# A graph network on one core: constants of two stages in PSUM, the edge payload ordered ahead of the table's filling, the adjacency windows written out, two residual sums moved to VectorE

**Profiler page.** How to read it: one execution, slowest core, us unless ns; L and a number is a source line. 1 busy time by engine, 2 the same in 40 slices (tenths; PEclk the granted TensorE clock), 3 DMA queues, 4 the chain that set the end, 5 groups by cost and what they waited for, 6 DMA issues and landing times.

```text
span 2420.3 us, 50282 instructions
## 1 busy us (share of the span) xinstructions
PE 1801.7 (74%) x12717; PEld 1218.1 (50%) x12797; DVE 1685.5 (70%) x4031; ACT 1197.0 (49%) x2058; POOL 1789.4 (74%) x1733
## 2 busy tenths in 40 slices
PE   0620888888886999999977777777777777777774
PEld 0620444444443555555555556555656555555553
DVE  8998877778777354212357777777777777777776
ACT  3103888788885101000155555555555555555552
POOL 1787777777777777777777777777777777777773
PEclk7555999999998999999967776777676777777675
DMA  9111101111111111111122222222222222222235
GB/s 279 28 28 55 24 19 25 29 25 28 25 29 38 26 30 29 26 29 28 27 72 63 61 62 64 61 64 61 62 63 61 62 60 63 63 61 63 61 58 35
DMA packets 148914, 124.00 MB, mean 51 GB/s; under 512 B 95712, under 2 KB 133840, under 8 KB 148821
## 3 DMA queue, kind: packets, MB, share of 16 engines
q0 software_dynamic: 55184, 73.72, 12.7%
q1 hardware_dynamic: 90420, 48.47, 7.8%
q10 hardware_dynamic: 3216, 0.82, 0.1%
HBM read 91.51 MB, written 31.37 MB: 51 GB/s over the span
## 4 chain that ended last, share of the span: by engine, by line
PE 29%; POOL 25%; issue 23%; DVE 10%; DVEq 5%; DMA 3%; SPq 2%; ACT 1%; POOLq 0%; ACTq 0%
POOL adj L396 20%; PE ps L1060 8%; PE ps L1094 6%; PE ps L1099 6%; POOL table_e L365 4%; DVEq L228 3%; DVE arena L587 3%; PE ps L1249 2%; SPq L291 2%; DMA adj<-table_q,adj 2%; PE ps L1252 2%; POOL adj L373 1%; PE ps L1140 1%; PE ps L1139 1%; DVE arena L598 1%
## 5 line engine op out<-in xcount | busy, mean ns | idle before, releaser
L396 POOL DMA_INDIRECT adj<-table_q,adj x856 | 870.7, 1017 | 281.4 <-issue 267.8
L365 POOL DMA_INDIRECT table_e<-payload,edge_at x806 | 848.5, 1053 | 304.6 <-issue 245.1
L1060 PE MATMUL ps<-arena 128*128 128x288 bf16 (+1 forms) x1911 | 431.9, 352 | 184.1 <-DVE arena L587 160.0
L1249 PE MATMUL ps<-adj 68*128 68x256 f32 x856 | 395.1, 554 | 203.0 <-issue 125.1
L1060 PEld LDWEIGHTS ps<-arena 128*128 128x128 bf16 x1960 | 209.3, 141 | 376.5 <-DVE arena L587 234.6
L783 DVE TENSOR_TENSOR adj<-ps,adj 128x512 f32<-128x512 f32 x214 | 148.0, 692 | 232.3 <-DMA adj<-table_q,adj 126.1
L1252 PEld LDWEIGHTS ps<-adj 128*128 128x128 bf16 x2568 | 250.3, 126 | 108.9 <-issue 60.0
L1252 PE MATMUL ps<-adj 128*128 x2568 | 296.2, 271 | 0.0
L587 DVE TENSOR_SCALAR arena<-arena 128x800 bf16<-128x800 int16 x588 | 242.6, 443 | 68.2 <-PE ps L1060 41.6
L1249 PEld LDWEIGHTS ps<-adj 68*128 68x128 f32 x856 | 173.0, 251 | 232.1 <-issue 206.3
L1000 ACT ACTIVATE adj<-adj 128x256 f32<-128x256 f32 x214 | 89.1, 416 | 281.5 <-DVE adj L796 281.5
(11 more groups left out here) (228 smaller groups left out, 2784.5 us busy)
## 6 DMA issues: line engine op xcount, KB each, us to landing
table_e<-arena SPq DMA_DIRECT2D x1, 14552.0 KB, 49.5
adj<-table_e SPq DMA_DIRECT2D x214, 68.0 KB
payload<-in_edges SPq DMA_DIRECT2D x62, 221.0 KB, 2.5
adj<-table_q,adj POOLq DMA_INDIRECT x856
table_e<-payload,edge_at POOLq DMA_INDIRECT x806
table_q<-adj SPq DMA_DIRECT2D x6, 256.0 KB, 3.2
arena<-in_x ACTq DMA_DIRECT2D x1, 800.0 KB, 5.8
out_x<-arena SPq DMA_DIRECT2D x1, 448.0 KB
```

The lines of the kernel that those rows point to most:

```text
L365: g.indirect_dma_start(out=table_e, out_offset=bass.IndirectOffsetOnAxis(ap=at, axis=0), in_=payload[:, b, c, :], in_offset=None).then_inc ...
L396: g.indirect_dma_start(out=pair_of("gq", k % 2, 512)[:, P * c:P * (c + 1)], out_offset=None, in_=table_q, in_offset=bass.IndirectOffsetOnA ...
L1060: last = mm(adj_acc[b][:, lo:lo + n], low, oh_mv[:, slot, lo:lo + n], start=start, stop=False)
L1249: mm(bank(4 + 3 * b)[:, P * c:P * (c + 2)], pair_of("et", b, 2 * P)[0:2 * PAYLOAD, P * (c // 2):P * (c // 2 + 1)], w_edge, start=True, sto ...
```

**Timings so far.**

| what | us |
|---|---|
| median of 3 runs | 2423.44 |
| the profiled execution's own time | 2423.04 |
| its span in the trace | 2420.3 |
| first write of the payload by GpSimd | 67.7 |
| adjacency: first and last start of the windows' key rows (L581, x98, 693 ns median) | 241.7 and 755.8 |
| aggregation rounds on TensorE | 779 to 1217 |
| last write of the payload starts / first gather starts | 1229.8 / 1235.9 |
| GpSimd's two residual sums, end | 2391.4 |

**Task.**

```python
# x (3125, 64); src, dst (103125,), dst sorted; edge_attr_16, edge_attr_32
h = relu(layernorm(x)); x = x + sage(h)       # segment mean over edges @ W_l + h @ W_r + last edge's attr @ W_e
h = relu(layernorm(x)); x = x + gcn(h)        # symmetric norm, segment sum, + b
h = relu(layernorm(x)); x = x + mean3(h)      # three rounds: segment mean, then @ weights[l].T
h = relu(layernorm(x))                        # last layer, per edge:
z = concat([h[src], h[dst], edge_attr_32])
m = segment_sum(sigmoid(z @ W_f + b_f) * softplus(z @ W_s + b_s), src)
x = x + h + (m - mean(m)) * rsqrt(var(m) + 1e-5) * gamma + beta
```

**Modification.** Tables of constants that VectorE reads as one of two tensor operands are copied once to PSUM and read there. The first two loads of the payload are ordered ahead of the filling. The adjacency windows are no loop of 7 runs of 14 any more but are written out; a window's late chunks come ahead of its fourth plain chunk and not at its end, the accumulator is cut in 416 and 384 columns with one copy for each, and the closing product with zeros is gone. In the last layer `x + h + beta` is computed by VectorE, group by group, and not by GpSimd at the end. Two halving maxima of the prologue are cut in seven.

```diff
+PARTS = ((0, 13), (13, TILES))
+TURN = 3
...
+        one = bank(6)[:, 128:129]
+        pair_no = bank(6)[:, 160:160 + PAIRS // 2 + 1].bitcast(i16)[:, 0:PAIRS]
+        edge_no = bank(6)[:, 384:512].bitcast(i16)
+        number = ps[:, 1024:2048].bitcast(i16).rearrange("p (n c) -> p n c", c=BLOCK)
+        lane_no = bank(7).bitcast(i16).rearrange("p (n c) -> p n c", c=STILL)
...
             sp.dma_start(S["src_i"], src_cols).then_inc(s_in, 16)
+            for b in range(2):
+                sp.dma_start(payload[:, b, :, :], edges[:, BATCH * b:BATCH * (b + 1), :]).then_inc(s_e32[b], 16)
             sp.wait_ge(s_fs, 1)
...
-            g.tensor_tensor(xs, xs, hs, ALU.add).then_inc(s_rest, 1)
-            pool.wait_ge(s_rest, 1)
-            g.tensor_tensor(xs, xs, vecs[:, 2:3, :].broadcast_to([P, TILES, FEAT]), ALU.add).then_inc(s_rest, 1)
...
+            link(dve.memset(one, 1.0))
-                every = ones[:, 0:1].broadcast_to([P, n])
+                every = one.broadcast_to([P, n])
...
+            for to, table in ((ps[:, 1024:2048], S["number"]), (bank(6)[:, 160:160 + PAIRS // 2], S["pair_no"][:, 0:PAIRS // 2 * 2]),
+                              (bank(6)[:, 384:512], S["edge_no"])):
+                link(dve.tensor_scalar(to.bitcast(i32), table.bitcast(i32), 0, None, ALU.logical_shift_right))
...
-            link(dve.tensor_tensor(seen_at, seen, S["pair_no"].unsqueeze(1).broadcast_to([P, TILES, PAIRS]), ALU.min))
+            link(dve.tensor_tensor(seen_at, seen, pair_no.unsqueeze(1).broadcast_to([P, TILES, PAIRS]), ALU.min))
             half = PAIRS // 2
-            link(dve.tensor_tensor(seen_at[:, :, 0:half], seen_at[:, :, 0:half], seen_at[:, :, half:PAIRS], ALU.max))
+            for g in range(GROUPS):
+                tt = tiles_of(g)
+                last = dve.tensor_tensor(seen_at[:, tt, 0:half], seen_at[:, tt, 0:half], seen_at[:, tt, half:PAIRS], ALU.max)
+            link(last)
...
+            link(dve.tensor_scalar(bank(7).bitcast(i32), B["iota_at"].bitcast(i32), 0, None, ALU.logical_shift_right))
...
             def low_rows(b, w):
-                dve.tensor_tensor(oh_lo[:, b, :, :], iota_at,
+                dve.tensor_tensor(oh_lo[:, b, :, :], lane_no,
...
-            with v.Fori(0, WINDOWS // RUN) as i:
...
+            for w in range(WINDOWS):
+                b, more = w % 2, w + 1 < WINDOWS
+                for k, c in enumerate(plain):
+                    if k == TURN:
+                        with v.Fori(0, count) as j:
+                            late_low(w, first, before, j)
+                            for a in range(2):
+                                late_row(first, j, a)
+                    still_row(w, first, c, k)
...
+                    link(dve.tensor_tensor(x_g, x_g, hs[:, tt, :], ALU.add))
+                    link(dve.tensor_tensor(x_g, x_g, vecs[:, 2:3, :].broadcast_to([P, n, FEAT]), ALU.add))
...
+            def window_copy(w):
+                act.wait_ge(s_free, (w + 1) * 2 + 2)
+                for h, (lo, hi) in enumerate(PARTS):
+                    last = a.copy(A3[:, lo:hi, ds(w * WIN, WIN)],
+                                  adj_acc(w % 2, h).rearrange("p (k d) -> p k d", d=WIN))
+                last.then_inc(s_adj, 1)
...
-                    for lo in range(0, MOV, 512):
-                        last = mm(adj_acc[b][:, lo:lo + 1], zeros[:, :], zeros[:, 0:1], start=False, stop=True)
```

More of the change, by code:

```diff
@@ L29 @@
 WINDOWS = NCOL // WIN
-RUN = 14
 MOV = TILES * WIN
+PARTS = ((0, 13), (13, TILES))
+TURN = 3
 STILL = 8
@@ L107, in gnn_program @@
                         ("oh_dhi", 2 * BLOCK * TILES // 2, bf16), ("oh_dlo", 2 * BLOCK * P // 2, bf16),
-                        ("number", BLOCK * P // 2, i16), ("seen_all", PAIRS * TILES, f32),
-                        ("pair_no", PAIRS // 2, i16), ("edge_no", 128, i16),
+                        ("seen_all", PAIRS * TILES, f32),
+                        ("number", BLOCK * P // 2, i16), ("pair_no", PAIRS // 2, i16), ("edge_no", 128, i16),
                         ("node_no", TILES, i32), ("node_f", TILES, f32), ("win_i", 3 * WINDOWS, i32),
@@ L115, in gnn_program @@
         hit = S["hit"].rearrange("p (q a w) -> p q a w", q=CPR, a=2)
-        number = S["number"].rearrange("p (n c) -> p n c", c=BLOCK)
         oh_tile = S["oh_tile"][:, 0:TILES * COLS].rearrange("p (t c) -> p t c", t=TILES)
@@ L150, in gnn_program @@
         ident16 = sb("ident16", [P, P], bf16)
-        zeros = sb("zeros", [P, P], bf16)
         ones = sb("ones", [P, P], f32)
@@ L179, in bank, with adj_acc @@
             return ps[:, 512 * b:512 * b + n]
-        adj_acc = [ps[:, 0:MOV], ps[:, 1024:1024 + MOV]]
+        one = bank(6)[:, 128:129]
[3 more added lines that the diff above has]
+        lane_no = bank(7).bitcast(i16).rearrange("p (n c) -> p n c", c=STILL)
+        def adj_acc(b, h):
+            lo, hi = PARTS[h]
+            return ps[:, 1024 * b + 512 * h:1024 * b + 512 * h + WIN * (hi - lo)]
         s_const = sem("s_const"); s_in = sem("s_in"); s_lines = sem("s_lines"); s_pair = sem("s_pair"); s_wz = sem("s_wz"); s_w = sem("s_w")
@@ L200, in gnn_program @@
         s_lo = sem("s_lo"); s_now = sem("s_now")
-        s_chunk = sem("s_chunk"); s_after = sem("s_after"); s_free = sem("s_free"); s_win = sem("s_win"); s_adj = sem("s_adj")
+        s_chunk = sem("s_chunk"); s_after = sem("s_after"); s_free = sem("s_free"); s_adj = sem("s_adj")
         s_x = sem("s_x"); s_var = sem("s_var"); s_std = sem("s_std"); s_y = sem("s_y"); s_y3 = sem("s_y3")
@@ L218, in gnn_program @@
         s_sc = sem("s_sc")
-        s_rest = sem("s_rest"); s_tile = sem("s_tile"); s_msg = sem("s_msg"); s_sum = sem("s_sum"); s_sq = sem("s_sq"); s_sqs = sem("s_sqs")
+        s_tile = sem("s_tile"); s_msg = sem("s_msg"); s_sum = sem("s_sum"); s_sq = sem("s_sq"); s_sqs = sem("s_sqs")
         s_bnv = sem("s_bnv"); s_bns = sem("s_bns"); s_fin = sem("s_fin"); s_out = sem("s_out")
@@ L292, in _ @@
             n_weights = len(moves)
-            for n in range(BATCHES):
+            for n in range(2, BATCHES):
                 b = n % 2
-                if n >= 2:
-                    sp.wait_ge(s_moved[b], 16 * BATCH * (n // 2))
+                sp.wait_ge(s_moved[b], 16 * BATCH * (n // 2))
                 sp.dma_start(payload[:, b, :, :], edges[:, BATCH * n:BATCH * (n + 1), :]).then_inc(s_e32[b], 16)
@@ L346, in _ @@
             g.iota(S["col_no"], pattern=[[1, COLS]], base=TABLE, channel_multiplier=0).then_inc(s_const, 1)
-            g.iota(number, pattern=[[1, P], [0, BLOCK]], base=0, channel_multiplier=0)
+            g.iota(S["number"].rearrange("p (n c) -> p n c", c=BLOCK), pattern=[[1, P], [0, BLOCK]], base=0, channel_multiplier=0)
             g.iota(S["pair_no"], pattern=[[1, PAIRS]], base=1, channel_multiplier=0)
@@ L427, in _ @@
             dve.memset(ones[:], 1.0)
-            dve.memset(zeros[:], 0.0)
             v.wait_ge(s_const, 1)
@@ L561, in _ @@
             same = W["same"].bitcast(i16).rearrange("p (t e) -> p t e", t=TILES)
-            link(dve.tensor_tensor(same, same, S["edge_no"].unsqueeze(1).broadcast_to([P, TILES, 256]), ALU.mult))
-            link(dve.tensor_tensor(same[:, :, 0:P], same[:, :, 0:P], same[:, :, P:256], ALU.max))
+            link(dve.tensor_tensor(same, same, edge_no.unsqueeze(1).broadcast_to([P, TILES, 256]), ALU.mult))
+            for g in range(GROUPS):
+                tt = tiles_of(g)
+                last = dve.tensor_tensor(same[:, tt, 0:P], same[:, tt, 0:P], same[:, tt, P:256], ALU.max)
+            link(last)
             link(dve.tensor_reduce(stat[:, 0, :], same[:, :, 0:P], AX.X, ALU.max))
@@ L594, in late_low @@
                 dve.scalar_tensor_tensor(oh_last[:, :, :], B["key_lo"][:, ds(c, 2)].unsqueeze(1).broadcast_to([P, P, 2]),
-                                         B["less"][:, ds(w, 1)], iota_at[:, :, 0:2], ALU.add, ALU.is_equal)
+                                         B["less"][:, ds(w, 1)], lane_no[:, :, 0:2], ALU.add, ALU.is_equal)
             def late_row(first, j, a):
@@ new lines, in _ @@
+            first, count, before = window_trip(v, 0)
+            nearby(0, 0, first)
+            low_rows(0, 0)
+            for w in range(WINDOWS):
[7 more added lines that the diff above has]
+                    still_row(w, first, c, k)
+                    if more:
+                        if k == 0:
+                            first_next = trip_value(v, w + 1, 0)
+                        elif k == TURN:
+                            nearby(1 - b, w + 1, first_next)
+                            count_next = trip_value(v, w + 1, 1)
+                            before_next = trip_value(v, w + 1, 2)
+                if more:
+                    v.wait_ge(s_free, w * 2 + 2)
+                    low_rows(1 - b, w + 1)
+                    first, count, before = first_next, count_next, before_next
@@ L843, in _ @@
             link(dve.tensor_tensor(bn[:, 2, :], bn[:, 2, :], vecs[:, 1, :], ALU.mult))
```

(46 more changed lines are left out.)

**Forecast.** The prediction took two chains meeting at the last layer as the bound, with prologue, adjacency and rounds last after the change: about 45 us there plus 6 us at the end, 2423 less 51, gives 2372 us, range 2350 to 2400.

**Effect.** The edit saved 1.6% of the run time.

The changed kernel took 2385.37 us in the median of 4 runs (2382.68 to 2385.53), the kernel before 2423.32 us beside it: a ratio of 0.9842 (0.9825 to 0.9859), 38 us less. The profiled execution took 2385.42 us, its span is 2383.6 us; it was 36.7 us longer before.

The account below looks back on a forecast made before the run.

Parts of the forecast that it names:

- Both chains must shrink: GpSimd's DMA queue and the prologue, adjacency and rounds chain both end near 1230 us, so time falls only if both shorten.
- The other chain ends last, 45 us earlier: Start of the last layer: the chain of VectorE's prologue, adjacency and TensorE's rounds ends last, about 45 us earlier.
- The adjacency's 4.75 to 4.8 us for a window: Adjacency stage: written out, a window is bounded by ScalarE at 4.75 us, 4.8 with gaps, against 5.3; near 45 us gained.
- The queue's 55 to 60 us: GpSimd's indirect DMA queue: earlier start and cheaper DMAs with constants in PSUM together shorten its chain by 55 to 60 us.
- an earlier start, 10 us: GpSimd's queue: the payload no longer lands behind the filling, so it starts near 57 us, 10 us earlier.
- an excess of 0.08 us on each of 806: GpSimd's 806 DMAs: most of 0.08 us extra on each goes with the constants in PSUM.
- the 2 us of copies to PSUM: VectorE's prologue: copying constants to PSUM costs 2 us, and an earlier row gather gives as much back.
- More where VectorE reads two SBUF tensors, and most of that excess goes: GpSimd's DMAs take 0.97 us beside one SBUF tensor read by VectorE, more beside two; constants in PSUM remove most excess.
- the forecast's rival: VectorE's 16-bit tensor_tensor: a PSUM operand halves its rate, prologue 63 us longer, time 2450 us; slower overall was given 0.07.
- The tail's 6 us: End of the last layer: without GpSimd's sums, which stretch VectorE's last products to 3.2 and 3.5 us, 6 us go.

**Why the prediction was right in sign and range, and wrong in which chain ends last.**

**The outcome and its main cause.** 2372 us were predicted, in a range of 2350 to 2400; 2385.37 us were measured, 0.9842 of the time before (0.9825 to 0.9859). The last layer can begin only when two chains have ended: GpSimd's queue, with 806 payload writes and 50 small gathers, and the chain of VectorE's prologue, TensorE's adjacency and rounds. Before the change the queue ended last, by an estimate some 3 us behind the other: with the old adjacency put back into the changed kernel the other chain let the first gather of the last layer start at 1230.5 us, and it ran there about 2 us ahead of the kernel before (last write of the node table issued at 1218.5 against 1220.4 us), where that gather started at 1235.9. The change made TensorE's chain about 100 us shorter and GpSimd's queue 32 us. The queue therefore still sets the start of the last layer, and the first gather there moved by its 32 us, from 1235.9 to 1203.8. With only the new adjacency stage the kernel took 2419.59 us (ratio 0.9993, 0.9983 to 1.0003); with everything but the new adjacency stage 2416.33 us (0.9981, 0.9972 to 0.9991). Neither half brings more than 0.2%, both bring 1.6%: that is two chains of nearly equal length, and what was measured is the smaller of two gains. That 2385 us lie in the range is in part luck: the forecast's smaller gain was 45 us, on the one chain, the measured one 32 us, on the other, and neither chain's gain came out as it had been added up (98 and not 45, 32 and not 55 to 60).

**Both chains must shrink: right.** The prediction said that the time falls only if both chains shrink, and the two runs above show it.

**The other chain ends last, 45 us earlier: this step failed.** The prediction had TensorE's chain 45 us shorter, GpSimd's 55 to 60, and so the former as the last. It came out the other way round. After the change VectorE stands idle for 62.6 us until an iota behind the payload writes has run, and between 150 and 1210 us nothing of the adjacency or of the rounds is on the chain of waits that ended last. With the old adjacency put back the queue had issued its last write by 1197 us and stood idle, but for two iotas, until 1230.5 us, 27.1 us of it in one wait in front of the first gather; there TensorE's chain was last.

**The adjacency's 4.75 to 4.8 us for a window: right bound, wrong size.** The prediction held that ScalarE would bound the stage, and it does now, busy in 98% of it. A window takes 4.28 us (the key rows start from 240.2 to 655.7 us, 97 steps). The forecast added the mean durations of ScalarE's four other instructions and 1.05 us for two copies (the terms make 4.71 and not 4.75, and 98 times 0.5 is 49 and not 45: slips too small to matter). The two copies take 0.87 us together, and three times in a window a recorded duration reaches about 0.1 us into the next instruction's, so that 4.53 us of durations take 4.28. The stage gave 98.5 us and not 45. Of the old length 73.4 us were ScalarE's waits in front of the 98 window copies until the closing product with zeros had run; in the changed kernel it waits 0.7 us there. With only the new adjacency stage, and all operands in SBUF, it gave the same, 238.2 to 654.1 us: this gain comes from how the windows are written, not from PSUM. Which of the parts (no restart after 14 windows, late chunks in the middle, equal halves, no closing product) brings how much wasn't tried, since none of it is on the path.

**The queue's 55 to 60 us: mis-sized, 32 measured.** It was the sum of an earlier start, 10 us, and of shorter payload writes with the constants in PSUM, most of an excess of 0.08 us on each of 806.
- The earlier start is there, 56.9 us and not 67.7, and adds nothing. Behind its first 65 writes the queue has 25 gathers of destination rows, and these need from VectorE, for each node, the last pair of edge chunks that holds one of its edges, which it has at 160.4 us. With the payload load put back behind the filling the queue started at 67.0 us, the wait shrank from 21.9 to 11.6 us, the row gathers started at 160.6 and not 160.9 us, and the kernel took 2378.14 us (0.9817, 0.9801 to 0.9833), no slower. The prediction set an earlier start of these gathers against the 2 us of copies to PSUM; it had no wait here, since before the change the queue arrived there at 172.9 us, after VectorE, which was done at 158.2.
- The relief in the first 65 writes is large, 103.9 us down to 81.1, and runs into the same wait. Start and relief together bring 12.0 us and not 33.6; either of them alone brings about as much, since with the payload load put back the row gathers start at 160.6 us and with the constants put back in SBUF at 159.1.
- "More where VectorE reads two SBUF tensors, and most of that excess goes" was too broad. What is added to the 12.0 us after the wait is 10.8 us up to the 140th DMA, 1.7 us in the adjacency to the 500th, and 7.6 us to the first gather of the last layer, some 5 of these because the busy adjacency stage ends earlier (with only the new adjacency stage it was 4.6). In the adjacency a DMA still comes every 1.35 us, as before, against 1.27 us in the rounds. VectorE's and ScalarE's work in it was squeezed into fewer microseconds, and VectorE's tensor_scalar with 128x800 reads SBUF as it did.

**The constants in PSUM.** VectorE's rate stayed, 1222 ns for 128x2048 against 1224, so the forecast's rival, in which an operand in PSUM halves that rate and the time rises to 2450 us, didn't come about. By the Trainium skill, "VectorE: DVE Perf Modes", section "Why PSUM operands drop a tier", an operand in PSUM limits an instruction to the packed mode with one port, which is what a 16-bit tensor_tensor uses anyway; the trace agrees. That they help another engine is shown by one run: with all constants back in SBUF and the rest kept the kernel took 2395.32 us (0.9893, 0.9876 to 0.9909), the DMAs beside VectorE's one-hot products took 1.11 and 1.26 us in turn and not 0.96, and the first gather of the last layer came 9.7 us later. From two single traces the 9.7 us are a rough figure; that the constants matter rests on the ratios, whose intervals don't overlap. The Trainium skill, "GPSIMD Engine Reference", section "1. Specifications", says that GpSimd's SBUF interfaces are shared with VectorE and contended when VectorE has two SBUF inputs or runs in a mode with two ports. The trace agrees on two SBUF inputs; a mode with two ports would fit the 1.35 us that remain in the adjacency, which no run here took apart.

**The tail's 6 us: 2.5 measured.** With GpSimd's two sums gone from the end the forecast took 6 us off what follows the last gather. The sums had stretched two of VectorE's last products, as the timeline of the kernel before shows:

```profile
2384.76 3.27 DVE L804 TENSOR_TENSOR adj<-adj 128x256 f32<-128x256 f32 x1
2388.12 3.46 DVE L807 CAST adj<-adj 128x256 bf16<-128x256 f32 x1
...
2393.42 0.68 DVE L783 TENSOR_TENSOR adj<-ps,adj 128x512 f32<-128x512 f32 x1
```

In the changed kernel the same cast takes 0.30 us, and then VectorE waits for the last gathers to land:

```profile
2351.71 0.30 DVE L819 CAST adj<-adj 128x256 bf16<-128x256 f32 x1
...
2356.91 0.69 DVE L795 TENSOR_TENSOR adj<-ps,adj 128x512 f32<-128x512 f32 x1 [2.86 <-DMA adj<-table_q,adj]
```

From the start of the last gather to the last such addition it was 10.2 us (2383.2 to 2393.4) and is 7.9 us (2349.0 to 2356.9), now set by the landing. More than half of what the sums had added to the two products had been hidden behind that landing, which the forecast left out. The time from the last gather to the end was 37.1 and 37.0 us in the two traces with the sums on GpSimd and 33.7 to 34.6 us in the four with them on VectorE.

**What to carry to other kernels.**

Where two chains meet, write down the end of each before and after, with every wait inside it; the gain is the smaller of the two, and a part of the change tried alone may show nothing though it is needed. An earlier start of a queue is worth nothing if the queue later waits on something that hasn't moved: look for the first point where it waits or where another engine arrived just in time. Moving a read-only operand from SBUF to PSUM can pay on an engine that never touches it.

**What the runs showed of the hardware that was not expected.**

- A 16-bit tensor_tensor of VectorE with one operand in PSUM takes as long as with both in SBUF (1222 and 1224 ns for 128x2048; for 128x1024 both forms lie between 680 and 693 ns), while GpSimd's indirect DMAs beside it fall from 1.11 and 1.26 us in turn to 0.96 us.
- Twenty matmuls of 416 and 384 columns ran back to back in 3.60 us at a granted clock of 0.99; before, with 512 and 288 columns and at 0.97, 15 recorded ones took 3.61 us. TensorE was busy 355.7 us in the new stage and 432.7 in the old, though the old trace has 1911 of the 1960 matmuls. The split, the order and the missing product with zeros changed together, so which of them does it is open.
